# Score maxima turned by TensorE and placed by ScalarE instead of VectorE's transposition and GpSimd's copies

### What does this kernel compute?

```python
x = L0_attn_x                                    # (1, 2048, 128)
# attention: 16 heads of 8, keys and queries with a rotary part, softmax in float32
attn = jnp.einsum('bhqd,bhkd->bhqk', query, key) / scale
attn = jax.nn.softmax(attn, axis=-1)
out = jnp.einsum('bhqk,bhkd->bhqd', attn, value)
# then the output projection, and
x = _layernorm(x + _L0_attn_ref(x, ...), axis=-1)
# the second half quantises x and weight in blocks of 32 to a 6-bit float grid
x = _layernorm(x + _L0_ffn_ref(x, weight, bias), axis=-1)
```

### What does the change do?

For units 1 to 6 GpSimd writes the three parts of the maxima into a wider buffer, `mwide`, where each head's parts lie at columns 0 and 64 of a block of 128. In a side job of the ring TensorE multiplies that block, as weights, with the negative identity (which turns it, so that VectorE's reduction no longer negates the maximum), and ScalarE copies the two groups of three rows out of PSUM into QS. VectorE's transposition and GpSimd's eight copies stay for unit 0, and VectorE's own path for the last unit. The side jobs come after steps 17, 25, 34, 42, 50 and 58. GpSimd zeroes `mwide` once near the start.

```diff
--- before.py
+++ after.py
@@ -116,7 +116,7 @@
 
 
 OPENING_SIDE = (("keys", (1, 0)), ("query", 1), ("keys", (0, 1)), ("keys", (1, 1)), ("keys", (0, 2)), ("value", 0), ("keys", (0, 3)), ("value", 1), ("keys", (1, 3)), ("second", 0), ("value", 2), ("value", 3))
-SIDE = {21: ("turn", ROT), 23: ("turn", TURN), 27: ("turn", LATENT), 49: ("turned_query", 0)}
+SIDE = {17: ("place", 1), 21: ("turn", ROT), 23: ("turn", TURN), 25: ("place", 2), 27: ("turn", LATENT), 34: ("place", 3), 42: ("place", 4), 49: ("turned_query", 0), 50: ("place", 5), 58: ("place", 6)}
 
 
 def max_at(t):
@@ -230,6 +230,7 @@
         rest_last = sb("rest_last", [P, 2 * QT])
         zeros = sb("zeros", [P, 2 * QT])
         mparts = sb("mparts", [P, QT, 2, QUAD], BF16)
+        mwide = sb("mwide", [P, QT, 2 * HALF], BF16)
         mrows = sb("mrows", [P, QT, 2, QUAD], BF16)
         outT = sb("outT", [P, NP, SQ])
         den_inv = sb("den_inv", [P, 2, SQ])
@@ -278,7 +279,7 @@
         u_stored, u_loaded = [[sem(f"{n}{c}") for c in range(NC)] for n in ("u_stored", "u_loaded")]
         u_ones_set = sem("u_ones_set")
         r_full, r_used, neg_ready, m_split = sem("r_full"), sem("r_used"), sem("neg_ready"), sem("m_split")
-        m_turned, max_set = sem("m_turned"), sem("max_set")
+        m_turned, max_set, wide_set = sem("m_turned"), sem("max_set"), sem("wide_set")
         pv_done, out_evac = sem("pv_done"), sem("out_evac")
         den_full, num_full = sem("den_full"), sem("num_full")
         inv_ready, oT_ready, oT_biased = [sem(n) for n in ("inv_ready", "oT_ready", "oT_biased")]
@@ -331,6 +332,9 @@
         WO_BANK = DEN_BANK, NUM_BANK = (R0 + 2, R0 + 3)
         LAST_BANK = (0, 1)
         W_BANK = R0
+
+        def placed(unit):
+            return 8 + unit if unit < LAST_UNIT else 8 + LAST_UNIT - 1 + 8
 
         def sums_units(job):
             return (range(0, 4), range(4, NP - 1))[job]
@@ -549,6 +553,11 @@
                         for c in range(NC):
                             mm = pe.matmul(ps[quad(c), b, :], second[:, what:what + QUAD], x_sb[:, chunk(c)], start=True,
                                            stop=True)
+                    elif kind == "place":
+                        pe.wait_ge(m_split, 4 * (what + 1))
+                        for t in range(QT):
+                            mm = pe.matmul(ps[0:HALF + NPART, b, t * P:(t + 1) * P], mwide[:, t, 0:HALF + NPART], negident,
+                                           start=True, stop=True)
                     elif kind == "turned_query":
                         pe.wait_ge(sel_turned_loaded, 16)
                         pe.wait_ge(turned_split, 4)
@@ -681,7 +690,9 @@
                 def tail_pair(j):
 
                     if j % 8 == 0:
-                        pe.wait_ge(max_set, 8 * (j // 8 + 1))
+                        pe.wait_ge(max_set, placed(j // 8))
+                        if 1 <= j // 8 < LAST_UNIT:
+                            pe.wait_ge(ring_read, slots_before("place", j // 8))
                     for step in (j, j + 1):
                         banks = [next_bank(), next_bank()]
                         for half in range(2):
@@ -842,6 +855,9 @@
                         n = what // QUAD
                         act.wait_ge(ring_read, slots_before("second", 0))
                         ins = act.activation(rotated[:, n, :], bank(b), ACT.Identity, bias=second[:, SECOND + n:SECOND + n + 1])
+                    elif kind == "place":
+                        act.copy(QS[max_rows(0), what, :], ps[max_rows(0), b, 0:SQ]).then_inc(max_set, 1)
+                        ins = act.copy(QS[max_rows(1), what, :], ps[max_rows(1), b, 0:SQ])
                     elif kind == "turned_query":
                         ins = act.copy(QS[0:REP, TURNING, :], ps[0:REP, b, 0:SQ])
                     else:
@@ -965,12 +981,12 @@
                     if unit >= 2:
                         dve.wait_ge(m_split, 4 * (unit - 1))
                     dve.tensor_reduce(negm[:, unit % 2, :], pmax[:, unit % 2, :, :], AX.X, ALU.max,
-                                      negate=True).then_inc(neg_ready, 1)
+                                      negate=unit in (0, LAST_UNIT)).then_inc(neg_ready, 1)
 
                 def turn_max(unit):
                     dve.wait_ge(m_split, 4 * (unit + 1))
                     if unit:
-                        dve.wait_ge(max_set, 8 * unit)
+                        dve.wait_ge(max_set, placed(0))
                     dve.transpose(mrows[:].rearrange("p t g q -> p (t g q)"),
                                   mparts[:].rearrange("p t g c -> p (t g c)")).then_inc(m_turned, 1)
 
@@ -978,7 +994,7 @@
                     neg = negm[:, LAST_UNIT % 2, :].rearrange("p (t g) -> p t g", t=QT)
                     none, rest = [ap[:].rearrange("p (t g) -> p t g", t=QT) for ap in (zeros, rest_last)]
                     dve.wait_ge(neg_ready, NP)
-                    dve.wait_ge(m_turned, LAST_UNIT)
+                    dve.wait_ge(m_turned, 1)
                     dve.tensor_tensor(mparts[:, :, :, 0], neg, none, ALU.add).then_inc(m_split, 1)
                     dve.wait_ge(m_split, 4 * LAST_UNIT + 1)
                     dve.tensor_tensor(rest, neg, mparts[:, :, :, 0], ALU.subtract).then_inc(m_split, 1)
@@ -988,7 +1004,7 @@
                     dve.tensor_tensor(mparts[:, :, :, 2], rest, mparts[:, :, :, 1], ALU.subtract).then_inc(m_split, 1)
 
                 def place_last():
-                    dve.wait_ge(m_turned, NP)
+                    dve.wait_ge(m_turned, 2)
                     for k in range(P // QUAD):
                         for g in range(2):
                             dst = QS[max_rows(g), LAST_UNIT, :].rearrange("p (t q) -> p t q", t=QT)[:, :, quad(k)]
@@ -1047,9 +1063,9 @@
 
                 for i in range(STEPS):
                     max_step(i)
+                    if i == last_max(0) + 1:
+                        turn_max(0)
                     for unit in range(NP):
-                        if i == last_max(unit) + (2 if 1 <= unit <= 5 else 1):
-                            turn_max(unit)
                         if i == last_max(unit):
                             unit_max(unit)
                 split_last()
@@ -1144,6 +1160,7 @@
                 pool.memset(VS[:, :, :, HD:VW], 1.0).then_inc(consts_set, 1)
                 pool.wait_ge(consts_set, 2)
                 pool.memset(mparts[:], 0.0).then_inc(consts_set, 1)
+                pool.memset(mwide[:], 0.0).then_inc(wide_set, 1)
 
                 def split_keys(n):
                     c = WIDE[n]
@@ -1194,7 +1211,9 @@
                     neg = negm[:, unit % 2, :]
 
                     def part(i):
-                        return mparts[:, :, :, i]
+                        if unit == 0:
+                            return mparts[:, :, :, i]
+                        return mwide[:].rearrange("p t (g c) -> p t g c", g=2)[:, :, :, i]
 
                     def tile(ap):
                         return ap.rearrange("p (t g) -> p t g", t=QT)
@@ -1202,8 +1221,10 @@
                     pool.wait_ge(consts_set, 3)
                     pool.wait_ge(zeros_set, 1)
                     pool.wait_ge(neg_ready, unit + 1)
-                    if unit:
-                        pool.wait_ge(m_turned, unit)
+                    if unit == 1:
+                        pool.wait_ge(wide_set, 1)
+                    elif unit:
+                        pool.wait_ge(max_set, placed(unit - 1))
                     pool.tensor_tensor(part(0), tile(neg), tile(zeros[:]), ALU.add).then_inc(m_split, 1)
                     pool.wait_ge(m_split, 4 * unit + 1)
                     pool.tensor_tensor(tile(negr[:]), tile(neg), part(0), ALU.subtract).then_inc(m_split, 1)
@@ -1225,8 +1246,9 @@
                     split_keys(n)
                 for unit in range(LAST_UNIT):
                     split_max(unit)
-                    place_max(unit)
-                    pool.wait_ge(max_set, 8 * (unit + 1))
+                    if unit == 0:
+                        place_max(unit)
+                        pool.wait_ge(max_set, placed(unit))
                     if unit == 2:
                         for step in range(4):
                             rotate(step)
```

### What does the profiler show before the change?

How to read it: one execution, slowest core, us unless ns; L and a number is a source line. 1 busy time by engine, 2 the same in 40 slices (tenths; PEclk the granted TensorE clock), 3 DMA queues, 4 the chain that set the end, 5 groups by cost and what they waited for, 6 DMA issues and landing times.

```text
span 123.2 us, 3117 instructions; the slowest of 8 cores (121.8 to 123.2 us)
## 1 busy us (share of the span) xinstructions
PE 112.8 (92%) x1148; PEld 49.5 (40%) x1149; DVE 103.4 (84%) x184; ACT 89.2 (72%) x179; POOL 40.9 (33%) x114
## 2 busy tenths in 40 slices
PE   6999998999899999999999999998998979999930
PEld 2376353567333334233333334433333434464520
DVE  4047788998799979899999899999999897759962
ACT  4036466451999899899999999999989999861030
POOL 7701905503225023885792502502740010100000
PEclk9999999999999999999999999999999999999995
DMA  4894432436587140000003220000000000000001
GB/s 103 187 261 139 131 88 77 135 102 174 177 221 196 46 109 11 0 0 5 0 0 58 73 69 0 5 0 0 5 3 0 5 0 0 5 0 0 3 0 43
DMA packets 4997, 7.49 MB, mean 61 GB/s; under 512 B 962, under 2 KB 3346, under 8 KB 4982
## 3 DMA queue, kind: packets, MB, share of 16 engines
q1 hardware_dynamic: 4982, 7.29, 22.3%
HBM read 5.75 MB, written 1.53 MB: 59 GB/s over the span
## 4 chain that ended last, share of the span: by engine, by line
PE 61%; ACT 18%; DVE 13%; issue 5%; DVEq 0%; ACTq 0%
PE ps L647 19%; ACT probs L857 12%; PE ps L630 11%; PE ps L596 10%; DVE pmax L960 4%; PE ps L440 4%; PE ps L491 3%; PE ps L459 3%; PE ps L550 2%; PE ps L543 2%; ACT outT L868 1%; PE ps L677 1%; PE ps L446 1%; ACT KS L826 1%; ACT k_wide L822 1%
## 5 line engine op out<-in xcount | busy, mean ns | idle before, releaser
L960 DVE TENSOR_REDUCE pmax<-ps 128x2 f32<-128x1024 f32 x64 | 75.0, 1217 | 5.4 <-PE ps L596 5.0
L857 ACT ACTIVATE probs<-ps 128x512 f32<-128x512 f32 x128 | 67.4, 608 | 3.0 <-PE ps L630 2.7
L647 PE MATMUL ps<-probs,VS 128*9 128x256 f32 x512 | 38.5, 381 | 2.0 <-ACT outT L868 2.0
L630 PE MATMUL ps<-QS,KS 51*128 51x256 bf16 x256 | 34.8, 272 | 1.2 <-ACT probs L857 0.6
L596 PE MATMUL ps<-KS,QS 51*128 51x512 bf16 x128 | 34.9, 383 | 0.5 <-ACT KS L826 0.2
L630 PEld LDWEIGHTS ps<-QS,KS 51*128 51x128 bf16 x256 | 13.8, 94 | 27.7 <-issue 10.5
L1221 POOL COPY QS<-mrows 3x64 bf16<-3x64 bf16 x52 | 11.9, 229 | 10.4 <-DVE mrows L974 7.8
L647 PEld LDWEIGHTS ps<-probs,VS 128*9 128x9 f32 x512 | 8.4, 88 | 15.9 <-ACT probs L857 10.1
L596 PEld LDWEIGHTS ps<-KS,QS 51*128 51x128 bf16 x128 | 10.1, 93 | 7.7 <-DVE pmax L960 3.8
L440 PE MATMUL ps<-warm 128*128 128x512 bf16 x37 | 10.7, 454 | 1.0 <-DVE warm L926 1.0
L1207 POOL TENSOR_TENSOR mparts<-negm,zeros 128x4 bf16<-128x4 f32 x7 | 1.5, 214 | 25.9 <-DVE negm L967 25.9
(11 more groups left out here) (142 smaller groups left out, 107.4 us busy)
## 6 DMA issues: line engine op xcount, KB each, us to landing
k_parts<-k_bf SPq DMA_DIRECT2D x8, 120.0 KB
KS<-k_parts SPq DMA_DIRECT2D x10, 96.0 KB
KS<-k_parts SPq DMA_DIRECT2D x10, 64.0 KB
late_sb<-w_late SPq DMA_DIRECT2D x1, 579.5 KB, 11.1
x_sb<-xT SPq DMA_DIRECT2D x2, 256.0 KB, 5.2
x_sb<-xT SPq DMA_DIRECT2D x1, 512.0 KB, 8.4
tab_sb<-tables SPq DMA_DIRECT2D x1, 512.0 KB, 5.1
KS<-k_parts SPq DMA_DIRECT2D x10, 32.0 KB
```

The lines of the kernel that those rows point to most:

```text
L630: mm = pe.matmul(bank(b)[:, half * SQ:(half + 1) * SQ], KS[rows, unit, kb * P:(kb + 1) * P], QS[rows, unit, :], start=True, stop=True)
L647: mm = pe.matmul(ps[tile * QUAD:tile * QUAD + VW, PVB, 0:SQ], VS[:, 2 * pairs + half, 2 * unit + g, :], probs[:, j % PROBS, g, half * SQ:( ...
L857: act.activation(probs[:, j % PROBS, g, :], bank(b), ACT.Exp, scale=INV_TEMP).then_inc(ring_read, 1)
L960: dve.tensor_reduce(pmax[:, unit % 2, 2 * qt:2 * qt + 2, kc], ps[:, b:b + 2, :], AX.X, ALU.max).then_inc(r_used, 1)
```

### How long did it take before?

| | |
|---|---|
| median of 3 runs | 124.74 us (124.28 to 125.03) |
| the profiled execution's own time | 124.95 us |
| its span, slowest core | 123.2 us (cores 121.8 to 123.2) |
| mean granted TensorE clock of the cores | 0.982 to 0.994 |
| PE busy | 112.8 us, 92% |
| VectorE (DVE) busy | 103.4 us, 84% |
| ScalarE (ACT) busy | 89.2 us, 72% |
| GpSimd (POOL) busy | 40.9 us, 33% |
| L960 DVE maximum of the scores, x64 | 75.0 us, 1217 ns each |
| L857 ACT exponentials, x128 | 67.4 us, 608 ns each |
| L1221 POOL copies of the maxima, x52 | 11.9 us, 229 ns each |
| L974 DVE transposition, x8 | 301 to 311 ns each |

### Faster or slower?

New time over old: 1.0218, so slower.

The changed kernel takes 127.62 us (median of 4 runs, 127.39 to 127.69), against 124.78 us in the same comparison before. The ratio is 1.0218, with a 95% interval of 1.0204 to 1.0231: slower by 2.8 us.

The account below looks back on a forecast made before the run. The prediction took VectorE to set the pace by a hair; six transpositions gone free 1.4 us there, but the lead passes to TensorE, so 0.3 us of gain is kept: 124.4 us, range 123.0 to 126.0 us.

Parts of the forecast that it names:

- the prediction's own 0.3 us for each placing: TensorE, a unit's eight steps with a placing: they grow from 8.7 to about 9.0 us.
- VectorE set the pace by a hair: From about 35 to 95 us: VectorE's reductions take 1.14 us each, against a TensorE step of 1.09 us.
- TensorE's eight steps as 8.7 us: TensorE's time for eight steps before the change, besides its wait for the evacuation at each unit's start; VectorE's about 9.45.
- The gain kept, put at 0.3 us: Whole kernel: of 1.4 us freed on VectorE by six transpositions, 0.3 us stays as the lead passes to TensorE.
- Two matmuls at 0.15 to 0.2 us: TensorE, each of six placings: two added matmuls with 128 columns take 0.15 to 0.2 us each, by estimate.
- ScalarE takes its copies back within a unit: ScalarE: copies of about 0.6 us per placing, recovered from 0.06 to 0.11 us spare a step within eight steps.
- A wait of 0.1 us for the bank: Score banks: the placing uses one of three, which costs 0.1 us of waiting.
- A wait of 0.5 us for the split parts at the first two placings: Placings 1 and 2: TensorE may wait 0.5 us for GpSimd's last part, half hidden by the second maximum banks.
- The prediction's own strongest argument for a slower kernel: Each placing: copies delay ScalarE, banks fill, TensorE and VectorE stall 0.5 us six times; 126.3 us. Chance of slower: 0.25.

### Why was the prediction wrong?

The changed kernel takes 127.62 us, 2.8 us more than before, where 124.4 us and a range up to 126.0 us were forecast. The main cause is that TensorE, with its waits for ScalarE, set the pace, and that TensorE and ScalarE, which take over the turning and placing, had almost no time to spare at those places. Five of the six placings cost TensorE's stream 0.48 to 0.50 us each in the trace (for unit 3, two steps of 1.42 and 1.24 us in place of 1.09) and the first 0.82 us, 3.3 us together, of which some 0.6 us were won back, mainly in steps that had been held before; the time freed on VectorE is worth 0.16 us. Of the 3.2 us between forecast and measurement, the first step below explains some 2.1 us, as the prediction's own 0.3 us for each placing make 1.8 us slower and not 0.3 us faster once TensorE leads, and the cost of a placing, 0.48 us and not 0.3, the other 1.1 us.

- That VectorE set the pace by a hair: wrong, and the step that failed first. It was read from six reductions at 1.14 us each against a TensorE step of 1.09 us. With the six transpositions alone taken away the kernel took 124.69 us against 124.85 us, ratio 0.9989, and VectorE waited 6.4 us for TensorE instead of 5.0. VectorE has two pairs of banks, so it can run late by a block and catch up wherever TensorE is held by something else: 0.41 us at five of the units' starts, 0.86 us at each of three projections, and the steps with two sets of second scores. The prediction took TensorE's eight steps as 8.7 us, left these out or named them as "besides", and so found VectorE ahead. Over the stretch from 35 to 95 us the trace before has 58.2 us of 59.35 taken up on TensorE, its waits for ScalarE included, and 56.6 of 60.3 on VectorE. The gain kept, put at 0.3 us, was the net of a gain of 1.4 us that was not there.
- Two matmuls at 0.15 to 0.2 us: a little low. They took 0.23 us, and with the matmuls alone added the kernel took 126.13 us, 0.24 us for each placing above the run with only the transpositions gone. The Trainium skill, page "TensorE: Matmul & The Clock Gate", section "Wait — 56ns, not 53.3ns?", has 55.6 ns from one warm 128-column matmul to the next, an estimate of 0.11 us for two. The trace has twice that and decides; in its rows each matmul comes with a weight load of 0.11 us.
- ScalarE takes its copies back within a unit: true over a unit, and of no help. It is late for the next bank. A pair of copies holds it for 0.75 us, where 0.6 us were estimated; with one of each pair left out the kernel took 126.55 us, 1.07 us less than with both. With the copies alone, from SBUF and 0.84 us a pair, TensorE lost 0.55 us at unit 3 and 0.71 to 0.75 us at each of the last three placings, and the kernel took 128.22 us. ScalarE's own pace was read a little too slow: 1.03 us a step is the span of four exponentials with the end of the last; from the starts of six in a row (3.10 us, less the 0.61 us of the last, over five) it is 1.00 us.
- A wait of 0.1 us for the bank: the wait is there, at 0.10 us in the placing's own step, but a second one of 0.15 us behind the copies was left out of the sum.
- A wait of 0.5 us for the split parts at the first two placings: 0.33 us at the first, none at the second. It hardly matters.
- The prediction's own strongest argument for a slower kernel, that the copies hold up ScalarE, the banks fill and TensorE stands still 0.5 us six times: right as a mechanism, and near in size, as the trace shows 0.48 us for matmuls and waits together. Its time of 126.3 us was too low because it took the 1.4 us of VectorE off again. Without that, 124.7 and six times 0.5 us give 127.7 us.

What is not settled: the shares of matmuls, slot and copies depend on the order in which they are taken away. The matmuls are worth 1.44 us alone and 0.12 us beside the copies; one PSUM copy with the slot adds 0.42 us to the matmuls, the second copy 1.07 us. The slot without copies was not tried. With the two copies of a pair one to three steps apart the kernel took 128.96 us, but at four placings TensorE then waited for the row itself; at the first two, where it did not, the copies cost 0.65 us in place of 1.29.

### What carries over to other kernels?

An engine whose instructions stand back to back need not set the pace: with a buffer of one block it can trail the leader and catch up at the leader's stops, so add up a whole period of each engine, stops included, before putting a price on freed time. Here 1.4 us freed on the engine that followed were worth 0.16 us, and 1.4 us added to the one that led cost 1.44 us. The Trainium skill, page "Perfetto Trace Analysis", section "Identifying the Most-Contended Engine", says to work on the engine with the highest occupancy and, as matmul busy time is no good measure of TensorE's headroom, to judge that engine by its matmul FLOPs and the busy share of its weight loads. Here the order of the plain busy shares, 92% for TensorE against 84% for VectorE, is what the run that freed VectorE alone bore out, while the weight loads' share was 40%. And where a chain of engines shares a few banks, ask of an added instruction not whether its engine has spare time on average, but how long a hold the free banks can bridge: here 0.1 to 0.3 us, by how late ScalarE already was, against a hold of 0.75 to 0.84 us.

### What did the runs show of the hardware?

Two bf16 matmuls of 128 columns, each with its own load of 128x67 weights, took 0.23 us of TensorE's stream at a granted clock of 1.00 of full speed (2.4 GHz), in the changed kernel and alone alike. A ScalarE copy of 3 partitions x 256 elements took 0.34 to 0.36 us from PSUM, hardly less than the 0.40 us of one of 128 partitions x 256; from SBUF, pairs took 0.81 to 0.83 us. So three rows cost ScalarE nearly as much as a full tile, and at its pace more: the exponential behind the 128x256 copy starts 0.25 us after that copy does (64.40 and 64.65 in the kernel before), and what follows each of the small PSUM copies 0.37 to 0.38 us after it.
